# Expert output bias and scale kept in SBUF: GpSimd adds the bias, VectorE reads the scale, TensorE no longer selects them

## The chip, the cores and the metric

One Trainium2 chip, one core, one launch. The metric is the device time of one execution in microseconds (us). The kernel before has three timed executions and one that the hardware profiler recorded.

## The reference, cut to what matters

A decoder layer on 2 x 512 tokens of width 128, float32: differential self-attention, cross-attention, and a mixture of 8 experts of which each token takes its two best, each step with a residual and a layer norm. The change lies in the experts:

```
def _expert_ffn(xf, Wi_e, bi_e, Wg_e, bg_e, Wo_e, bo_e, g_e, b_e):
    h = gelu(xf @ Wi_e + bi_e) * sigmoid(xf @ Wg_e + bg_e)
    r = xf + (h @ Wo_e + bo_e)
    mu, var = mean(r), mean(square(r - mu))
    return (r - mu) * rsqrt(var + EPS) * g_e + b_e
probs = softmax(xf @ Wr + br);  topw, topi = top_k(probs, 2);  topw = topw / sum(topw)
out = sum over the two experts e of topw_e * expert_e(xf)
```

`bo_e` is the output bias and `g_e` (gamma) the scale of an expert, a row of 128 numbers each.

## The kernel before, in words

All engines run hand-written programs and meet only on semaphores; the order of instructions on each engine is the order of the code. Self-attention and cross-attention fill the first 310 us. Then comes the expert stage.

**Dispatch.** The tokens are handled in two batches of 512. For each batch VectorE computes the two experts of every token and the slot of each (`take_slots`), and GpSimd scatters the token rows to HBM with eight indirect DMAs (`scatter`), so that the rows of one expert lie together. SyncE (SP) loads them back as 15 tiles of 128 rows (`load_rows`, two DMAs: the first three tiles, then the rest). Each tile belongs to one expert. Which one stands in `tile_map`, two whole numbers per batch with one base-8 digit per tile. SP and TensorE load these words into registers (`load_places`), divide and take the rest, and so find the address of a tile's weights. The second batch is dispatched while the tiles of the first are computed.

**The loop over 30 tiles (n = 0 to 29).** In pass n TensorE does `up(n)` (8 matmuls into two PSUM banks, weights from a ring of four), its side work, the transpose of the rows of tile n+2 (`turn_rows_of`), and `down(n-2)`. ScalarE applies gelu and tanh with the input biases and copies the transposed rows. VectorE does `gated(n)` (writes `hidden`: gelu times gate) and `take_down(n-2)`. Beside the tiles VectorE also picks the experts of the second batch and writes its slot numbers (passes 3 to 7), and combines and normalises the first batch (passes 19 to 23).

**The lines of the change.** In `down(n)` TensorE first runs a selecting matmul (L1892): a column of `select`, broadcast, picks from `expert_rows` (bfloat16 parts of all experts' rows; the three parts add up to float32) the doubled output bias and the scale of the tile's expert, and puts them, the same on all 128 partitions, into the tile's PSUM bank: bias in columns 0 to 127, scale in 128 to 255. Four down matmuls (L1896; 8 passes in the trace) add the expert's output onto the bias columns. Before all this it waits until `z` of tile n-2 has left the bank. `take_down(n)` on VectorE then does four operations, each waiting for the one before: L1300 `left` = 2 x rows + PSUM, L1302 statistics, L1303 mean and variance, L1304 `z` = (`left` - mean) x scale, the scale read from PSUM. GpSimd writes `z` of the tile to HBM with an indirect DMA (`store_result`, L909), out of a ring of six. After a batch SP loads the results back in token order and VectorE combines the two experts of each token.

GpSimd's queue in this stage: the copy of the second batch's rows (L924), `store_result` 0 to 3, the scatters of the second batch (L901), `store_result` 4 to 29. SP's queue: the output weights of all experts (`wo_all`, 2 MB), the wait for the tile map, up weights 0 to 3, rows of the first batch, up weights 4 to 15, rows of the second batch, the other up weights. VectorE's queue between the loops: the second batch's norm, `read_owners(0)` (L1280 to L1282), then the tile loop.

Of the kernel before, what the change touches and what calls it, by code (L numbers as in the profile page):

```python
# [25 lines left out]
ALU = mybir.AluOpType  # L26
# [3 lines left out]
P = 128  # L30
# [52 lines left out]
SIDE_BANK, ROWS_T_BANK, DOWN_BANK = 1, 2, [6, 7]  # L83
Z_RING, XW = 6, D + 1
W_RING = 4
ROWS_LOAD, RESULTS_LOAD = 15, 20
# [68 lines left out]
def decoder_layer(nc, A, out):  # L155
    ctx = ExitStack()
    with ctx:
# [125 lines left out]
        x2_second = sb("x2_second", [P, NT, XW])  # L283
        sb("w_end", [P, (2 * NE - W_RING) * 2 * F - NT * XW])
        wo_all = sb("wo_all", [P, NE, FT, D])
# [30 lines left out]
        def rest_values(b):  # L316
# [32 lines left out]
            "squared", "squares_summed", "x1_counted", "x1_rooted", "pool_step", "proj_added", "final_scales",  # L349
            "first_ready", "stored")}  # L350
        alone_loaded = [sem(f"alone_loaded{n}") for n in range(4)]
# [17 lines left out]
        def results_stored(engine, b):  # L369

            for n in range(Z_RING):
                engine.wait_ge(z_stored[n], 16 * sum(1 for m in range(GT * (b + 1)) if m % Z_RING == n))

        def slot_index(b, t, k):
# [70 lines left out]
        def _(sp):  # L445
# [121 lines left out]
            def load_weights(n):  # L567

                if n >= W_RING:
                    sp.wait_ge(S["up_ready"], 2 * (n - W_RING + 1))  # L570
                sp.dma_start(w_ring[:, n % W_RING, :],
                             A["Wig"].rearrange("e p m f -> (e p) (m f)")[bass.ds(places_of[n] * P, P), :]).then_inc(w_loaded[n % W_RING], 16)

            sp.wait_ge(S["xpv_ready"], QT * XOB)
            sp.wait_ge(S["bias_split"], 1)
# [225 lines left out]
        def _(pool):  # L801
# [96 lines left out]
            def scatter(b, k):  # L898

                for t in range(QT):  # L900
                    nc.gpsimd.indirect_dma_start(slots[b], slot_index(b, t, k),  # L901
                                                 (x2_rows, x2_second)[k][:, b * QT + t, :], None).then_inc(scattered[b], 16)

            def store_result(n):

                b, t = divmod(n, GT)
                pool.wait_ge(S["z_ready"], n + 1)
                pool.wait_ge(S["owner_ready"], b + 1)
                nc.gpsimd.indirect_dma_start(results[b], bass.IndirectOffsetOnAxis(owner[:, b, t:t + 1], 0),  # L909
                                             z[:, n % Z_RING, :], None, bounds_check=2 * TB - 1,  # L910
                                             oob_is_err=False).then_inc(z_stored[n % Z_RING], 16)
# [18 lines left out]
            scatter(0, 1)  # L930
            second_copy(1)
            for n in range(TILES):
                store_result(n)
                if n == SCATTER_AFTER:
                    pool.wait_ge(S["slots_ready"], 2)
                    scatter(1, 0)
                    pool.wait_ge(S["second_copied"], 2)
                    scatter(1, 1)

        @block.vector  # L940
        def _(dve):
# [350 lines left out]
            def take_down(n):  # L1292

                b, t = divmod(n, GT)
                home, own = bank[DOWN_BANK[n % 2]], z[:, n % Z_RING, :]
                stats = small[:, 0, 6 * QT:6 * QT + 6]
                dve.wait_ge(S["down_ready"], n + 1)
                if n >= Z_RING:
                    dve.wait_ge(z_stored[n % Z_RING], 16 * (n // Z_RING))
                link(nc.vector.scalar_tensor_tensor(out=left[:, n % 2, :], in0=slot_rows[b][:, t, 0:D], scalar=2.0,  # L1300
                                                    in1=home[:, 0:D], op0=ALU.mult, op1=ALU.add))
                link(nc.vector.bn_stats(stats, left[:, n % 2, :]))  # L1302
                link(nc.vector.bn_aggr(own[:, D:ZW], stats))  # L1303
                nc.vector.scalar_tensor_tensor(out=own[:, 0:D], in0=left[:, n % 2, :], scalar=own[:, D:D + 1],  # L1304
                                               in1=home[:, D:2 * D], op0=ALU.subtract, op1=ALU.mult).then_inc(S["z_ready"], 1)

# [85 lines left out]
            normalise(x2[:, QT:NT, :], x2[:, QT:NT, :], QT).then_inc(S["x2_ready"], 1)  # L1392
            read_owners(0)
            for n in range(1, TILES + 2):
                if n == LOGITS_TILE:
                    take_logits(1)
# [48 lines left out]
        def _(pe):  # L1445
# [435 lines left out]
            def down(n):  # L1881
# [3 lines left out]
                if n >= 2:  # L1885
                    pe.wait_ge(S["z_ready"], n - 1)
                elif n:
                    pe.wait_ge(S["x2T_copied"], NB)
                else:
                    pe.wait_ge(S["xtr_copied"], 2 * NT)  # L1890
                    pe.wait_ge(S["wo_loaded"], 16 * 4)
                nc.tensor.matmul(home[:, 0:2 * D], select[0:96, b, t:t + 1].broadcast_to([96, P]), expert_rows[:, 2 * F:ER],  # L1892
                                 start=True, stop=False, skip_group_check=True)
                pe.wait_ge(S["hidden_done"], n + 1)
                for f in range(FT):
                    ins = nc.tensor.matmul(home[:, 0:D], hidden[:, n % 2, f * P:(f + 1) * P],  # L1896
                                           wo_flat[:, bass.ds(places_of[n] * (FT * D) + f * D, D)],
                                           start=False, stop=(f == FT - 1), skip_group_check=True)
                ins.then_inc(S["down_ready"], 1)
# [89 lines left out]
```

## Time and profile before

| what | value |
|---|---|
| timed executions | 430.14, 432.67, 435.98 us; median 432.67 |
| the profiled execution's own time | 430.22 us |
| its span, first to last instruction | 428.4 us |
| mean granted TensorE clock | 0.976 of full speed |
| TensorE busy | 386.6 us (90%) |
| VectorE busy | 290.1 us (68%) |
| ScalarE busy | 224.7 us (52%) |
| GpSimd busy | 123.4 us (29%) |

Names in the profile: PE is TensorE's matmul row, PEld its weight loads, which run beside the matmuls, DVE is VectorE, ACT is ScalarE, POOL is GpSimd, SP is SyncE. A q behind the name (SPq, PEldq) marks an instruction that the engine's sequencer handles itself: register work, a DMA issue. L1304 is line 1304 of the kernel. Times of rows in a timeline or in the chain are microseconds from the start of the span. "[0.87 <-ACT gate L770]" says that the engine had stood idle for 0.87 us and that this instruction ended it. Matmuls are pipelined: the duration of one is longer than the time by which it delays the next, and the chain of waits shows the latter. The selecting matmul writes `bank` and so do the down matmuls; the up matmuls write `duo` in even passes and `bank` in odd ones.

### The profile page before, as it was taken

How to read it: one execution, taken by the hardware profiler on the slowest of the kernel's cores; microseconds unless marked ns; L12 is line 12 of the kernel's file. 1: busy time of each engine (PE TensorE's matmuls, PEld its weight loads, DVE VectorE, ACT ScalarE, POOL GpSimd, SP SyncE). 2: the span in 40 equal slices, each digit the busy share in tenths (PEclk: the TensorE clock that was granted, in tenths of full speed). 3: DMA queues.
4: the chain of work that ended last, by engine and by line, in shares of the span. 5: the costliest groups of instructions: out<-in, count | busy, mean ns of one | idle time of the engine just before them, and what ended most of it. 6: DMA issues, size and time to landing. Idle time of an engine off the chain costs nothing.

```text
span 428.4 us, 9674 instructions
## 1 busy us (share of the span) xinstructions
PE 386.6 (90%) x3635; PEld 312.0 (73%) x3656; DVE 290.1 (68%) x754; ACT 224.7 (52%) x562; POOL 123.4 (29%) x190
## 2 busy tenths in 40 slices
PE   6797999999999989999999989999899999999910
PEld 3475666666666666866699977699889999999900
DVE  7589968888788887655475534362267975679636
ACT  3732766666666667735611125611279876777700
POOL 8200334535555534200000000042002674223420
PEclk9899999999999999999999999999999999999975
DMA  4874054250111100010000000087144678466120
GB/s 148 252 230 103 28 138 119 52 122 28 27 43 36 27 3 3 2 63 1 2 0 2 2 0 2 22 222 245 48 145 158 184 211 268 133 250 202 48 58 24
DMA packets 37822, 39.07 MB, mean 91 GB/s; under 512 B 6162, under 2 KB 32895, under 8 KB 37776
## 3 DMA queue, kind: packets, MB, share of 16 engines
q1 hardware_dynamic: 35216, 35.64, 28.6%
q0 software_dynamic: 1472, 2.13, 1.5%
q10 hardware_dynamic: 1088, 0.67, 0.6%
q8 instruction: 30, 0.49, 0.5%
q14 instruction: 16, 0.13, 0.1%
HBM read 29.47 MB, written 9.75 MB: 92 GB/s over the span
## 4 chain that ended last, share of the span: by engine, by line
PE 71%; DVE 16%; ACT 6%; issue 3%; DMA 2%; POOL 0%; SPq 0%; POOLq 0%; DVEq 0%; ACTq 0%
PE bank L1564 9%; DVE neg_max L1075 8%; PE duo L1516 7%; PE bank L1812 6%; PE bank L1549 5%; PE duo L1812 4%; PE bank L1896 4%; PE duo L1877 4%; PE bank L1877 4%; PE duo L1720 3%; PE duo L1520 2%; PE duo L1666 2%; PE bank L1481 2%; PE duo L1618 2%; PE duo L1781 2%
## 5 line engine op out<-in xcount | busy, mean ns | idle before, releaser
L687 ACT ACTIVATE probs<-bank 128x512 f32<-128x512 f32 x160 | 87.7, 599 | 47.6 <-PE bank L1549 46.7
L1075 DVE TENSOR_REDUCE neg_max<-duo 128x2 f32<-128x1024 f32 (+2 forms) x96 | 96.6, 1036 | 12.7 <-PE duo L1520 12.6
L881 POOL TENSOR_SCALAR_AFFINE_SELECT probs<-probs 128x512 f32<-128x512 f32 x64 | 40.5, 637 | 97.5 <-ACT probs L687 97.5
L909 POOL DMA_INDIRECT results<-z,owner x30 | 30.1, 1003 | 50.6 <-DVE z L1304 46.1
L1564 PE MATMUL bank<-probs,v_now 128*32 128x128 f32 (+2 forms) x896 | 41.3, 322 | 0.0
L1171 DVE TENSOR_REDUCE xneg<-duo 128x3 f32<-128x462 f32 (+1 forms) x48 | 27.0, 582 | 14.7 <-PE duo L1668 14.4
L704 ACT COPY wkv<-bank 128x512 f32<-128x512 f32 x16 | 8.6, 589 | 47.4 <-PE bank L1712 47.4
L1564 PEld LDWEIGHTS bank<-probs,v_now 128*32 128x32 f32 x896 | 23.8, 109 | 12.2 <-issue 6.2
L924 POOL COPY x_second<-x_both 128x512 f32<-128x512 f32 x2 | 1.2, 612 | 108.3 <-DVE x_both L982 108.3
L1896 PE MATMUL bank<-wo_all,hidden 128*128 x240 | 31.9, 276 | 0.5 <-DVE hidden L1289 0.5
L1289 DVE SCALAR_TENSOR_TENSOR hidden<-gate,gelu 128x512 f32<-128x512 f32 x30 | 20.8, 693 | 17.1 <-ACT gate L770 9.1
L1896 PEld LDWEIGHTS bank<-wo_all,hidden 128*128 128x128 f32 x240 | 29.2, 191 | 1.3 <-issue 0.9
L1812 PE MATMUL bank<-early,probs 128*128 128x65 f32 (+2 forms) x208 | 30.0, 284 | 0.0
L1520 PE MATMUL duo<-maskb,identb 128*128 128x128 bf16 (+2 forms) x176 | 29.8, 243 | 0.0
L1877 PE MATMUL duo<-rows_T,w_ring 128*128 128x128 f32 x240 | 29.4, 275 | 0.3 <-issue 0.3
L1877 PE MATMUL bank<-rows_T,w_ring 128*128 128x128 f32 x240 | 29.3, 275 | 0.0
L1877 PEld LDWEIGHTS duo<-rows_T,w_ring 128*128 128x128 f32 x240 | 28.0, 192 | 0.4 <-issue 0.4
L1877 PEld LDWEIGHTS bank<-rows_T,w_ring 128*128 128x128 f32 x240 | 28.0, 192 | 0.0
L1812 PEld LDWEIGHTS bank<-early,probs 128*128 128x128 f32 x208 | 27.2, 191 | 0.5
L1516 PE MATMUL duo<-x_both,stacks 128*128 128x128 bf16 (+3 forms) x120 | 23.8, 296 | 4.1 <-DVE neg_max L1075 2.5
L1516 PE MATMUL duo<-k_late,stacks 128*128 128x128 bf16 (+3 forms) x120 | 23.8, 296 | 3.5 <-DVE neg_max L1075 1.2
L1549 PE MATMUL bank<-stacks,k_late 128*128 128x128 bf16 (+2 forms) x224 | 26.6, 243 | 0.0
(263 smaller groups left out, 799.1 us busy)
## 6 DMA issues: line engine op xcount, KB each, us to landing
w_ring<-in_Wig SPq DMA_DIRECT2D x30, 512.0 KB, 4.5
stacks<-scratch SPq DMA_DIRECT2D x16, 128.0 KB, 2.2
wo_all<-in_Wo_e SPq DMA_DIRECT2D x4, 512.0 KB, 5.7
slots<-x SPq DMA_DIRECT2D x2, 967.5 KB, 7.0
scratch<-early SPq DMA_DIRECT2D x6, 256.0 KB, 3.6
scratch<-x SPq DMA_DIRECT2D x4, 256.0 KB, 2.4
x_both<-scratch SPq DMA_DIRECT2D x32, 32.0 KB, 1.9
k_late<-scratch SPq DMA_DIRECT2D x32, 32.0 KB, 2.0
```

The costliest lines, as they stand in the source:

```text
L687: nc.scalar.activation(to, source, ACT.Exp).then_inc(S["exp_done"], 1)
L881: nc.gpsimd.affine_select(out=blocks, in_=blocks, compare_op=ALU.is_ge, fill=0.0, base=0, pattern=[[0, QT], [1, P]], channel_multiplier=-1 ...
L909: nc.gpsimd.indirect_dma_start(results[b], bass.IndirectOffsetOnAxis(owner[:, b, t:t + 1], 0), z[:, n % Z_RING, :], None, bounds_check=2 * ...
L1075: nc.vector.tensor_reduce(neg_max[:, s % 2, heads[0]:heads[-1] + 1, qt], source, AX.X, ALU.max, negate=True).then_inc(S["slot_free"], 1)
L1171: nc.vector.tensor_reduce(xneg[:, t, HPC * c:HPC * c + w], bank[ring[m % QT_CHUNKS % len(ring)]][:, 0:w * KC].rearrange("p (h s) -> p h s" ...
L1516: nc.tensor.matmul(to[:, at:at + w], stacks[:, b, 0, qt * P:(qt + 1) * P], k_alone[b][:, h, 0:w], start=(at == 0), stop=False, skip_group_ ...
L1520: ins = nc.tensor.matmul(to, identb[:, :], maskb[:, :].unsqueeze(1).broadcast_to([P, each, P]), start=False, stop=True, skip_group_check=True)
L1549: ins = nc.tensor.matmul(to[:, at:at + k * P], k_alone[b][:, h, j * P:(j + 1) * P], stacks[:, b, 0, t * P:(t + k) * P], start=(at == 0), s ...
L1564: ins = nc.tensor.matmul(bank[6][32 * h:32 * h + 32, t * P:(t + k) * P], v_now[:, s % 2, j, h // 2, :], pr[s % 2][:, h, col:col + k * P], ...
L1812: ins = nc.tensor.matmul(bank[3 + c][:, at:at + 65 * heads], xprobs[:, tile, t * P:(t + 1) * P], vblock[:, NB - 1 - b, own:own + 65 * head ...
L1877: ins = nc.tensor.matmul(to[:, f * P:(f + 1) * P], w_ring[:, n % W_RING, m * F + f * P:m * F + (f + 1) * P], rows_T[:, n % 2, :], start=Tr ...
L1896: ins = nc.tensor.matmul(home[:, 0:D], hidden[:, n % 2, f * P:(f + 1) * P], wo_flat[:, bass.ds(places_of[n] * (FT * D) + f * D, D)], start ...
```

## The change

- The bias and the scale of all eight experts are loaded once, broadcast over the 128 partitions, into `expert_bc` (1 MB in SBUF). SP issues this load behind those of `wo_all`, ahead of its wait for the tile map. Where it lands and where `with_bo` lies, older tensors have been read by then.
- `tile_experts` loads the tile map into registers on GpSimd and on VectorE, once per batch; `expert_row` reads one expert's row of `expert_bc` at an address from such a register.
- GpSimd: `add_bo(n)` adds the expert's bias to the rows of tile n, into a ring of eight. Six adds are made before the first `store_result`; after that one add follows each store, six tiles ahead.
- VectorE: L1300 takes the rows with the bias in place of the rows, with one more wait (`bo_added`). L1304 takes the scale from SBUF in place of PSUM.
- TensorE: no selecting matmul. The first of the down matmuls starts the bank anew. `down(n)` waits for `left` of tile n-2 (`left_done`), no longer for its `z`.

```
+BO_RING, BO_AHEAD = 8, 6
...
+        sb("w_gap", [P, 1016])
+        expert_bc = sb("expert_bc", [P, NE * 2 * D])
+        with_bo = sb("with_bo", [P, BO_RING, D])
...
+        def tile_experts(engine, b):
+            engine.wait_ge(S["tiles_ready"], b + 1)
+            words = [engine.value_load(tile_map[0:1, b, n:n + 1], min_val=0, max_val=NE ** DIGITS - 1) for n in range(2)]
+            return [words[t // DIGITS] // NE ** (t % DIGITS) % NE for t in range(GT)]
+        def expert_row(place, k):
+            return expert_bc[:, bass.ds(place * (2 * D) + k * D, D)]
...
+            sp.wait_ge(S["exp_done"], UNITS * STEPS)
+            sp.wait_ge(S["xst_ready"], 1)
+            sp.dma_start(expert_bc[:, :].rearrange("p (e w) -> p e w", e=NE),
+                         A["bo_gamma"].unsqueeze(0).broadcast_to([P, NE, 2 * D])).then_inc(S["expert_bc_loaded"], 16)
             sp.wait_ge(S["xpv_ready"], QT * XOB)
...
+            def add_bo(n):
+                b, t = divmod(n, GT)
+                rows_ready(pool, n)
+                if n >= BO_RING:
+                    pool.wait_ge(S["left_done"], n - BO_RING + 1)
+                nc.gpsimd.tensor_tensor(with_bo[:, n % BO_RING, :], slot_rows[b][:, t, 0:D], expert_row(places_of[n], 0),
+                                        ALU.add).then_inc(S["bo_added"], 1)
...
             second_copy(1)
+            pool.wait_ge(S["expert_bc_loaded"], 16)
+            places_of = tile_experts(nc.gpsimd, 0)
+            for n in range(BO_AHEAD):
+                add_bo(n)
             for n in range(TILES):
                 store_result(n)
+                if n == GT - BO_AHEAD - 1:
+                    places_of = places_of + tile_experts(nc.gpsimd, 1)
+                if n + BO_AHEAD < TILES:
+                    add_bo(n + BO_AHEAD)
                 if n == SCATTER_AFTER:
...
-                link(nc.vector.scalar_tensor_tensor(out=left[:, n % 2, :], in0=slot_rows[b][:, t, 0:D], scalar=2.0,
-                                                    in1=home[:, 0:D], op0=ALU.mult, op1=ALU.add))
+                dve.wait_ge(S["bo_added"], n + 1)
+                nc.vector.scalar_tensor_tensor(out=left[:, n % 2, :], in0=with_bo[:, n % BO_RING, :], scalar=2.0,
+                                               in1=home[:, 0:D], op0=ALU.mult, op1=ALU.add).then_inc(S["left_done"], 1)
+                dve.wait_ge(S["left_done"], n + 1)
                 link(nc.vector.bn_stats(stats, left[:, n % 2, :]))
                 link(nc.vector.bn_aggr(own[:, D:ZW], stats))
                 nc.vector.scalar_tensor_tensor(out=own[:, 0:D], in0=left[:, n % 2, :], scalar=own[:, D:D + 1],
-                                               in1=home[:, D:2 * D], op0=ALU.subtract, op1=ALU.mult).then_inc(S["z_ready"], 1)
+                                               in1=expert_row(places_of[n], 1), op0=ALU.subtract, op1=ALU.mult).then_inc(S["z_ready"], 1)
...
             read_owners(0)
+            dve.wait_ge(S["expert_bc_loaded"], 16)
+            places_of = tile_experts(nc.vector, 0)
             for n in range(1, TILES + 2):
+                if n == GT:
+                    places_of = places_of + tile_experts(nc.vector, 1)
...
                 if n >= 2:
-                    pe.wait_ge(S["z_ready"], n - 1)
+                    pe.wait_ge(S["left_done"], n - 1)
...
-                nc.tensor.matmul(home[:, 0:2 * D], select[0:96, b, t:t + 1].broadcast_to([96, P]), expert_rows[:, 2 * F:ER],
-                                 start=True, stop=False, skip_group_check=True)
                 pe.wait_ge(S["hidden_done"], n + 1)
                 for f in range(FT):
                     ins = nc.tensor.matmul(home[:, 0:D], hidden[:, n % 2, f * P:(f + 1) * P],
                                            wo_flat[:, bass.ds(places_of[n] * (FT * D) + f * D, D)],
-                                           start=False, stop=(f == FT - 1), skip_group_check=True)
+                                           start=(f == 0), stop=(f == FT - 1), skip_group_check=True)
```

## Rows read from the trace of the kernel before

**Rows 1.** Busy time by stretch: PE, PEld, DVE, ACT, POOL; clock, DMA share, GB/s

```profile
280.00:290.00 10.00, 10.00 (x85) 9.73 (x85) 5.79 (x26) 1.07 (x2) 6.02 (x6) 1.00 0.82 206
355.00:365.00 10.00, 9.73 (x84) 9.25 (x84) 5.70 (x17) 6.22 (x26) 3.22 (x4) 1.00 0.81 280
385.00:393.00 8.00, 8.00 (x72) 7.74 (x70) 7.31 (x32) 6.17 (x26) 1.95 (x2) 1.00 0.67 209
```

**Rows 2.** Chain that ended last, in order of time: start, us, what (one pass)

```profile
344.95 0.11 PE bank L1892
345.06 0.89 PE bank L1896 x8
345.95 1.79 PE bank L1877 x16
```

**Rows 3.** Groups by line and shape from 315 us on: busy us, mean ns

```profile
L1892 PE MATMUL bank<-expert_rows,select 96*128 96x256 bf16 x30 | 8.2, 275 | 0.6 <-DVE z L1304 0.6
```

**Rows 4.** Timeline, VectorE and TensorE, 376 to 400 us

```profile
376.68 0.69 DVE L1289 SCALAR_TENSOR_TENSOR hidden<-gate,gelu 128x512 f32<-128x512 f32 x1 [1.54 <-PE bank L1896]
...
392.08 0.28 DVE L1300 SCALAR_TENSOR_TENSOR left<-late_rows,bank 128x128 f32<-128x128 f32 x1
...
393.35 0.28 PE L1892 MATMUL bank<-expert_rows,select 96*128 96x256 bf16 x1 [0.31 <-DVE z L1304]
...
397.85 0.69 DVE L1289 SCALAR_TENSOR_TENSOR hidden<-gate,gelu 128x512 f32<-128x512 f32 x1
...
399.32 0.35 DVE L1304 SCALAR_TENSOR_TENSOR z<-left,z,bank 128x128 f32<-128x128 f32 x1
```

**Rows 5.** Register work of the sequencers, by line: ns min/median/max, first and last start

```profile
L564 SPq TENSOR_LOAD <-tile_map x4: 264/297/475, 285.6 to 345.8; - x4
...
L571 SPq FUSED_REGOPS  x30: 95/126/172, 287.0 to 393.0; - x30
...
L1896 PEldq FUSED_REGOPS  x120: 46/46/165, 319.3 to 408.4; - x120
```

**Rows 6.** Groups by line and shape, GpSimd

```profile
L403 POOL TENSOR_TENSOR outputs<-wqT,small 128x128 f32<-128x128 f32 x4 | 1.5, 416 | 0.1
```

**Rows 7.** Timeline, GpSimd at 319 us; then VectorE's line 1281 by itself

```profile
319.13 0.61 POOL L924 COPY x_second<-x_both 128x512 f32<-128x512 f32 x1 [26.65 <-DVE x_both L982]
...
L1281 DVE SCALAR_TENSOR_TENSOR v_now<-first_rows,v_now x1: 585/585/585, 319.2 to 319.2; 128x15 f32<-128x15 f32 x1
L1281 DVE SCALAR_TENSOR_TENSOR v_now<-late_rows,v_now x1: 180/180/180, 365.2 to 365.2; 128x15 f32<-128x15 f32 x1
```

**Rows 8.** The first batch's rows (`first_rows`): who reads and loads them

```profile
L1860 PE MATMUL duo<-columns,first_rows x15: 272/273/308, 309.2 to 350.9; 128*128 128x128 f32 x15
...
L551 SPq DMA_DIRECT2D first_rows<-slots x2: 383/949/1515, 295.9 to 296.3; - x2
...
DMA to landing us min/median/max: 3.1/4.5/5.9
```

**Rows 9.** Timeline to the second batch's first transpose; then that load's landing times

```profile
329.23 0.69 DVE L1289 SCALAR_TENSOR_TENSOR hidden<-gate,gelu 128x512 f32<-128x512 f32 x1 [0.87 <-ACT gate L770]
...
336.11 0.17 DVE L1259 CAST slots_i<-v_now 128x8 int32<-128x8 f32 x1
...
351.14 0.92 SPq L551 DMA_DIRECT2D late_rows<-slots  x2
...
354.54 0.33 PE L1860 MATMUL duo<-columns,late_rows 128*128 128x128 f32 x1
...
DMA to landing us min/median/max: 2.9/4.8/6.7
```

**Rows 10.** Timeline, VectorE at the end of the tile loop

```profile
409.31 0.29 DVE L1300 SCALAR_TENSOR_TENSOR left<-late_rows,bank 128x128 f32<-128x128 f32 x1 [0.30 <-PE bank L1896]
```

**Rows 11.** Timeline, the second batch's logits on VectorE and their exponentials on ScalarE

```profile
323.85 0.19 DVE L1205 TENSOR_TENSOR gatew<-gatew,v_now 128x32 f32<-128x32 f32 x1
...
325.42 0.23 ACT L718 ACTIVATE gatew<-gatew 128x32 f32<-128x32 f32 x1
```

More of the change, by code:

```diff
@@ L283, in decoder_layer @@
         x2_second = sb("x2_second", [P, NT, XW])
-        sb("w_end", [P, (2 * NE - W_RING) * 2 * F - NT * XW])
+        sb("w_gap", [P, 1016])
+        expert_bc = sb("expert_bc", [P, NE * 2 * D])
+        with_bo = sb("with_bo", [P, BO_RING, D])
+        sb("w_end", [P, (2 * NE - W_RING) * 2 * F - NT * XW - 1016 - NE * 2 * D - BO_RING * D])
         wo_all = sb("wo_all", [P, NE, FT, D])
@@ L349, in decoder_layer @@
             "squared", "squares_summed", "x1_counted", "x1_rooted", "pool_step", "proj_added", "final_scales",
-            "first_ready", "stored")}
+            "first_ready", "stored", "expert_bc_loaded", "bo_added", "left_done")}
         alone_loaded = [sem(f"alone_loaded{n}") for n in range(4)]
@@ L1972 @@
         "beta": a[ff + "beta"],
+        "bo_gamma": np.concatenate([a[ff + n] for n in ("bo", "gamma")], axis=1),
         "tri_ones": np.stack([np.triu(np.ones((P, P)), 1), np.ones((P, P))], axis=1).astype(ml_dtypes.bfloat16),
```

## The prediction

> **What bounds the kernel now.** I read the page's strips first, then the busy times by stretch, the chain of waits, and last the timeline of the expert stage. The change acts only from about 316 us on, in the loop over 30 expert tiles, so that stage alone sets what it is worth. There TensorE is busy without a break: 9.73 of 10 us from 355 on, 8.00 of 8 from 385 on, while VectorE is at 5.70 in the first of these stretches and at 7.31 in the second [rows 1]. So TensorE is the bound, and in places VectorE is close behind it. The chain of waits shows one tile as a row of TensorE pieces: 0.11 us for the selecting matmul, 0.89 for the down matmuls, 1.79 for the up matmuls, and a transpose of about 0.1 [rows 2]; a plain tile takes about 2.9 us. After the last tile some 18 us remain, gather, combine and norm, which the change leaves alone.
>
> I call the down matmuls of tile n "down n", and so on, n from 0 to 29. The profiled execution took 430.22 us (span 428.4); the three timed runs have a median of 432.67. 2% of that, 8.7 us, is about what a measurement of this kernel can tell from no change. All sums below are shifts against the profiled execution.
>
> **TensorE loses 30 selecting matmuls.** Their group reads 8.2 us busy, 275 ns each [rows 3], but that is pipelined; in the chain each holds the path for 0.11 us [rows 2]. 30 x 0.11 = 3.3 us is the most that can come from here. Down n now waits for `left` of tile n-2 and no longer for its `z`, which comes three operations later. In the trace that wait ended late in one place: down 23 started 0.31 us late for `z` [rows 4].
>
> **VectorE gains an address computation per tile.** The scale is read at an address that depends on the tile's expert. The trace before shows no such operation on VectorE. Its nearest row is SyncE, which decodes the same digits for its weight loads: 126 ns, from 95 to 172; TensorE's repeated, shorter form takes 46 [rows 5]. The computation inherits the wait for the mean, so it starts only when BATCH_NORM_AGGREGATE is done, and `z` is dispatched behind it. I take 0.2 us per tile, the SyncE row with something for the dispatch, and bounds of 0.05 (TensorE's) and 0.3. The `z` operation itself, now with two SBUF operands, I leave at its length. The wait for `bo_added` costs nothing as long as GpSimd is six tiles ahead. VectorE also loads the two words of the tile map, twice. SyncE's loads take 297 ns each [rows 5], with a decoding like the above some 0.9 us a time for the two. The second time, at tile 15, falls before 365 us, where VectorE is idle for some 40% [rows 1]. The first comes right at the start.
>
> **GpSimd gains 30 adds.** Its only row of this kind and shape is 416 ns [rows 6]. GpSimd itself has room: it is busy 3.22 of 10 us in plain tiles [rows 1], and the add and its address take some 0.6 us of a tile's 2.9. What counts is what an add does to VectorE. At 319.13 us a GpSimd COPY ran for 0.61 us, and a VectorE operation with two SBUF inputs of only 15 columns, begun at 319.19, took 585 ns and ended with it; the same operation later, with GpSimd free of such work, took 180 [rows 7]. So an add can hold VectorE's `hidden`, and now `z` too, for up to 0.42 us. The Trainium skill, "GPSIMD Engine Reference", section "Key points", says that the engine contends with VectorE instructions that have two SBUF inputs; by it the 416 ns of an add are to be counted on VectorE, and moving the scale from PSUM to SBUF puts `z` among the operations that are held, which speaks against the change; counted in full it gives the second rival's sum. The rows above agree. An add that falls beside `left` or a wait holds nothing, so I take 0.25 us per tile, an estimate, with bounds of 0 and 0.42, and count it only where VectorE has no idle time.
>
> **The new 1 MB load.** It sits on SP's queue behind the output weights, where SP next waits for the tile map. It can push the first up weights and the token rows. The rows were issued by 296.3 and took up to 5.9 us, so they landed by about 302; TensorE first touches them at 309.2 [rows 8]. At the 206 GB/s moved between 280 and 290 us [rows 1] 1 MB takes 5 us, which fits in the 7 of cover. Cost nothing; without that cover, up to 5 us minus the slack.
>
> **Where the gain would end: the second batch's rows.** This is the step that is late next. VectorE is full from 329.23, where it last waited (0.87 us, for ScalarE) [rows 9], until it writes the slot numbers of the second batch, at 336.28. That releases GpSimd's eight scatters and, once they landed, SP's load of the rows at 351.14, 2.9 us to landing: 354.04. TensorE transposes the first of them at 354.54 [rows 9]. So only 0.50 us of slack is there, and TensorE would come 8 x 0.11 = 0.88 us earlier (downs 3 to 10). Meanwhile VectorE has two more address computations (2 x 0.2) and about three adds (3 x 0.25) in that stretch: 1.15 us later. Rows land at 355.19, and the first transpose moves from 354.54 to there: **+0.65 us**. With the low bounds (0.1 us) the rows are there at 354.14: -0.4. With the high ones, and the 0.9 us of the first load on top (which the 0.87 us wait at 329 otherwise swallows), +2.3.
>
> **Downs 11 to 17**, with VectorE idle for some 40% [rows 1], pay in full: 7 x 0.11 = **-0.77**.
>
> **Tiles 18 to 27.** From 376.68, where VectorE last waited for TensorE, it is full until 399.67: it finishes the first batch's combine and norm beside the tiles. Down 23 needs `left` 21, which ended at 392.36; TensorE was ready at 393.04 and, held by `z` 21, began the down matmuls at 393.46 [rows 4]. New: four address computations (0.8) and four adds (1.0) come before it, so `left` 21 ends at 394.16: 0.7 late, and the selects saved up to there are gone. Tiles 25 to 27 give back 0.33, since the adds have ended by then and a tile needs of VectorE 1.82 us (from 397.85 to 399.67 [rows 4]) plus 0.2, less than TensorE's 2.8. **+0.4** (from -1.3 with the low bounds, where the wait for `z` goes too, to +1.45).
>
> **The tail.** Down 27 releases `left` 27; from there `z` 27, `hidden` 29, `left` 28, `z` 28, `left` 29 and `z` 29 follow each other on VectorE, in that order of the program. `left` 29 waited 0.30 us for down 29 [rows 10], which covers the computation of `z` 28; those of `z` 27 and `z` 29 count: **+0.4** (0.1 to 0.6). The selects of downs 28 and 29 stand in the shade of `hidden` 29 and give nothing.
>
> **Sum:** 0.65 - 0.77 + 0.4 + 0.4 = +0.7 us, that is 430.9 against 430.22; the bounds add up to -2.4 and +3.6. The profiled execution is near the lowest of its three runs (430.14 to 435.98); on their median the same shift gives 433.4. I predict the middle, 432.2, and no difference that can be measured.
>
> **Rivals.**
> - *The saving gets through* (20%): adds miss VectorE's two-input operations and the address computation costs 0.05. For it: VectorE has 2.8 - 1.82 = 1.0 us to spare in a plain tile, and down waits for less. Against it: the 0.50 us of slack at the second batch's rows stands even so. -2.4 us: 427.8, or 430.3 on the median.
> - *VectorE is held by every add* (17%): the add delays it by the full 0.42 and the address by 0.3. For it: the 585 ns row. Against it: `left` reads PSUM, and between tiles VectorE waits. It decides in the two stretches where VectorE is full: +3.6 us, 433.8, or 436.3 on the median, slower than before. To bound every tile, these extras would have to pass the 1.0 us to spare; each 0.1 us beyond would then cost 3 us, and beyond 1.3 us per tile it is over 2%.
> - *A slow start* (10%): if VectorE's and GpSimd's first loads and the six adds made ahead keep the second batch's logits back beyond 325.42, where ScalarE takes their exponentials [rows 11], the activations of tile 4 wait, and TensorE with them, microsecond for microsecond. VectorE had them ready at 324.04, 1.4 us before; with loads twice as long as SyncE's, +1.5 to +2 on the sum: 433.
>
> **How the numbers follow.** The forecast has 53%. The range, 427.5 to 437, takes in the low bound from the profiled run and the high one from the median, since either may be the level of the next runs. Faster by over 2% would need more than twice all the selects: 3%. Slower by over 2% is the far end of the second rival, or a stall that I don't see: 7%. Within 2%: 90%.
>
> **What would show it.** Right: no selecting matmul, a plain tile at about 2.8 us; a wait of TensorE of 1 to 2 us for the second batch's rows, and the scatters starting about 1 us later against the tile loop; `z` beginning about 0.2 us later behind its aggregate; `hidden` or `z` of 0.7 to 1.1 us beside a GpSimd add; a wait of TensorE for `left` near 390. Wrong: TensorE unbroken from tile 3 to tile 27 (the first rival), VectorE full in plain tiles (the second), or ScalarE waiting for the logits (the third).

## The result, and the profile after

The changed kernel is slower by half a per cent: 433.39 us median against 431.20 (21 executions of each), a ratio of 1.0053 with an interval of 1.0034 to 1.0072. That is inside 2%, so "same" by that bound, but it is not nothing: some +2.2 us, where I had forecast +0.7 and called it unmeasurable.

The profiled execution took 434.39 us (span 432.4, before 428.4). Of these 4.0 us, 1.12 lie ahead of everything that the change touches. In both kernels TensorE's granted clock is at half for a while near 20 us; in this execution it stayed there longer. First the stretches of the kernel before, then of the changed one (busy PE, PEld, DVE, ACT, POOL; granted clock, DMA share, GB/s):

```profile
22.00:24.00 2.00, 2.00 (x9) 1.71 (x9) 1.14 (x2) 0.94 (x3) 0.00 (x0) 0.89 0.49 127
24.00:26.00 2.00, 1.81 (x14) 1.17 (x13) 1.66 (x4) 0.98 (x2) 0.00 (x0) 1.00 0.38 118
```

```profile
22.00:24.00 2.00, 2.00 (x6) 1.55 (x6) 1.05 (x2) 0.60 (x1) 0.00 (x0) 0.50 0.34 100
24.00:26.00 2.00, 2.00 (x8) 1.39 (x7) 0.85 (x2) 0.79 (x2) 0.00 (x0) 0.70 0.46 123
```

The shift of matching instructions is +1.16 us at 29 us and still +1.12 at 312: the new 1 MB load, which took 9.6 us to land instead of the 5 that I had reckoned, cost nothing all the same. So I measure from the first up matmul on, which starts at 312.13 us before and at 313.25 after, and call the rest of the span *the stage*. Starts of up matmuls by the timeline, counted from there:

| stretch of the stage | before | after | shift | my term |
|---|---|---|---|---|
| to up 14 (second batch's rows) | 44.02 | 45.69 | +1.67 | +0.65 |
| up 14 to up 20 (plain tiles) | 20.27 | 19.61 | -0.66 | -0.77 |
| up 20 to up 29 (VectorE full) | 26.66 | 28.13 | +1.47 | +0.4 |
| up 29 to the end (tail) | 25.31 | 25.71 | +0.40 | +0.4 |
| stage | 116.26 | 119.14 | +2.88 | +0.7 |

Two terms came out about as worked out; the two in which VectorE is full are off by a microsecond each. (My -0.77 was for seven selects; six of them lie between up 14 and up 20.)

**Where TensorE waits now.** What TensorE waited for in the stage, before (us in total, times, longest):

```profile
PE bank L1727 <- DVE x_both L982: 0.8, 1, 0.8
PE bank L1892 <- DVE z L1304: 0.6, 2, 0.3
PE bank L1896 <- DVE hidden L1289: 0.5, 1, 0.5
PE duo L1877 <- issue: 0.3, 1, 0.3
PE duo L1860 <- ACT rows_T L752: 0.2, 1, 0.2
```

And after, with the timeline of the pieces that waited:

```profile
PE bank L1935 <- DVE left L1336: 3.7, 4, 1.5
PE duo L1901 <- ACT rows_T L770: 1.0, 1, 1.0
PE duo L1943 <- DVE gates_T L1347: 0.9, 1, 0.9
PE bank L1768 <- DVE x_both L1017: 0.8, 1, 0.8
PE duo L1918 <- issue: 0.8, 1, 0.8
```

```profile
352.76 0.38 PE L1943 MATMUL duo<-columns,v_now 128*8 128x128 f32 x2 [0.86 <-DVE gates_T L1347]
...
356.71 0.33 PE L1901 MATMUL duo<-columns,late_rows 128*128 128x128 f32 x1
356.98 1.15 PE L1935 MATMUL bank<-wo_all,hidden 128*128 x8
358.94 2.02 PE L1918 MATMUL duo<-rows_T,w_ring 128*128 128x128 f32 x16 [0.81 <-issue]
...
389.64 1.15 PE L1935 MATMUL bank<-wo_all,hidden 128*128 x8 [0.67 <-DVE left L1336]
...
393.05 1.15 PE L1935 MATMUL bank<-wo_all,hidden 128*128 x8 [0.35 <-DVE left L1336]
...
397.19 1.15 PE L1935 MATMUL bank<-wo_all,hidden 128*128 x8 [1.09 <-DVE left L1336]
...
411.95 0.37 PE L1935 MATMUL bank<-wo_all,hidden 128*128 x1 [1.54 <-DVE left L1336]
```

The selecting matmuls are gone, and a plain pass is down to 2.79 us (0.89 for the down matmuls, 1.79 for the up matmuls, 0.11 for a transpose). In their place stand a wait for the copied gates at 352.76, a longer gap before up 14 (0.81 us, in which TensorE's own sequencer reads the tile map; 0.27 before), and three waits put down to `left` between 389 and 398, 2.11 us together, where the kernel before had one of 0.31 [rows 4]. A wait of TensorE for the second batch's rows is not among them: their load is issued at 353.83 and takes 2.8 us to land, so the rows are there at 356.63, and the transpose that needs them starts at 356.71.

**VectorE, per tile.** The register work and the scale operation of line 1341, then the groups of `hidden` and of GpSimd's adds, from 313 us on (busy us, mean ns):

```profile
L1341 DVEq FUSED_REGOPS  x30: 130/170/209, 324.9 to 414.0; - x30
L1341 DVE SCALAR_TENSOR_TENSOR z<-left,z,expert_bc x30: 350/352/592, 325.1 to 414.2; 128x128 f32<-128x128 f32 x30
...
  DVE z L1340: 7.9, 30
```

```profile
L1324 DVE SCALAR_TENSOR_TENSOR hidden<-gate,gelu 128x512 f32<-128x512 f32 x30 | 22.2, 744 | 11.3 <-PE bank L1935 5.9 <-ACT gate L788 3.7 <-issue 1.5
```

```profile
L928 POOL TENSOR_TENSOR with_bo<-first_rows,expert_bc 128x128 f32<-128x128 f32 x15 | 8.1, 551 | 1.2 <-issue 1.0
L928 POOL TENSOR_TENSOR with_bo<-late_rows,expert_bc 128x128 f32<-128x128 f32 x15 | 7.1, 476 | 0.3
```

The address computation itself takes 0.17 us, and `z` starts 7.9/30 = 0.26 us behind its aggregate, where it was 0.04 before. Undisturbed, `z` takes the 0.35 us that it took out of PSUM. An add takes 476 to 551 ns (416 in [rows 6]). What one does to VectorE is seen at 403 us, on GpSimd and on VectorE:

```profile
403.08 0.47 POOL L928 TENSOR_TENSOR with_bo<-late_rows,expert_bc 128x128 f32<-128x128 f32 x1
```

```profile
402.87 0.35 DVE L1341 SCALAR_TENSOR_TENSOR z<-left,z,expert_bc 128x128 f32<-128x128 f32 x1 [0.23 <-DVE z L1340]
403.13 0.98 DVE L1324 SCALAR_TENSOR_TENSOR hidden<-gate,gelu 128x512 f32<-128x512 f32 x1
```

`hidden`, begun inside the add, took 0.98 us instead of 0.69. The two stretches in which VectorE never waits for another engine begin and end so, the first up to the second batch's slot numbers, the other up to `left` of tile 21:

```profile
330.77 0.69 DVE L1324 SCALAR_TENSOR_TENSOR hidden<-gate,gelu 128x512 f32<-128x512 f32 x1 [0.74 <-ACT gate L788]
...
338.92 0.17 DVE L1294 CAST slots_i<-v_now 128x8 int32<-128x8 f32 x1
...
378.82 0.69 DVE L1324 SCALAR_TENSOR_TENSOR hidden<-gate,gelu 128x512 f32<-128x512 f32 x1 [0.95 <-PE bank L1935]
...
396.71 0.27 DVE L1336 SCALAR_TENSOR_TENSOR left<-with_bo,bank 128x128 f32<-128x128 f32 x1
```

They take 8.32 and 18.16 us, where they took 7.05 [rows 9] and 15.68 [rows 4].

**The start.** VectorE's and ScalarE's timeline where the loop begins; behind them the register work of line 381:

```profile
320.30 0.58 DVE L1316 SCALAR_TENSOR_TENSOR v_now<-first_rows,v_now 128x15 f32<-128x15 f32 x1
320.92 0.18 DVE L1317 CAST owner<-v_now 128x15 int32<-128x15 f32 x1
322.55 1.56 DVE L1324 SCALAR_TENSOR_TENSOR hidden<-gate,gelu 128x512 f32<-128x512 f32 x2 [1.45 <-issue]
```

```profile
323.33 1.14 ACT L782 ACTIVATE gelu<-bank,bias_cols 128x128 f32<-128x128 f32 x4 [1.66 <-DVE hidden L1324]
...
326.97 0.23 ACT L736 ACTIVATE gatew<-gatew 128x32 f32<-128x32 f32 x1
```

```profile
L381 DVEq TENSOR_LOAD <-tile_map x4: 301/306/558, 321.0 to 365.6; - x4
```

VectorE stands still for 1.45 us while it reads and decodes the map. ScalarE's activations wait for `hidden`, and the exponentials of [rows 11] come at 326.97: with the 1.12 us taken off, 0.43 late. TensorE then waits 0.98 us for ScalarE's copy of the rows at 330.98 (0.22 before); this is the 1.0 us of `rows_T` in its list.

### The profile page after: what moved, and what is told of

Read it like the earlier page. It is cut to its first block, busy times and chain, and to the rows that moved or that the text cites. A ratio compares the mean times of both kernels' runs of the same rounds, so it can differ in the third digit from the quotient of the medians.

```text
span 432.4 us, 9810 instructions
## 1 busy us (share of the span) xinstructions
PE 387.2 (90%) x3626; PEld 310.2 (72%) x3626; DVE 293.2 (68%) x754; ACT 224.6 (52%) x562; POOL 139.7 (32%) x220
## 4 chain that ended last, share of the span: by engine, by line
PE 70%; DVE 18%; ACT 5%; issue 4%; DMA 2%; DVEq 1%; POOL 0%; SPq 0%; POOLq 0%; ACTq 0%
PE bank L1605 9%; DVE neg_max L1110 8%; PE duo L1557 7%; PE bank L1853 6%; PE bank L1590 5%; PE bank L1935 4%; PE duo L1853 4%; PE bank L1918 4%; PE duo L1918 4%; PE duo L1761 3%; PE duo L1561 2%; PE duo L1707 2%; PE bank L1522 2%; PE duo L1659 2%; PE bank L1753 2%
## 5 line engine op out<-in xcount | busy, mean ns | idle before, releaser
L936 POOL DMA_INDIRECT results<-z,owner x30 | 31.9, 1065 | 35.5 <-DVE z L1341 32.6
L1324 DVE SCALAR_TENSOR_TENSOR hidden<-gate,gelu 128x512 f32<-128x512 f32 x30 | 22.2, 744 | 11.3 <-PE bank L1935 5.9
L1557 PE MATMUL duo<-x_both,stacks 128*128 128x512 bf16 (+3 forms) x128 | 25.5, 302 | 3.6 <-DVE neg_max L1110 2.4
L1557 PE MATMUL duo<-k_late,stacks 128*128 128x512 bf16 (+3 forms) x128 | 25.5, 302 | 2.7 <-DVE neg_max L1110 1.7
```

The costliest lines, as they stand in the source:

```text
L1557: nc.tensor.matmul(to[:, at:at + w], stacks[:, b, 0, qt * P:(qt + 1) * P], k_alone[b][:, h, 0:w], start=(at == 0), stop=False, skip_group_ ...
```

## The experiments

My theory after the result: three late feeders hold TensorE, each at the same two places. They are (a) the *address* computed behind every aggregate, (b) GpSimd's *adds*, and (c) the *loads* of the tile map, on VectorE at the start and on TensorE before up 14. The rivals gave the loss to one of the three. Each edit below undoes one of them in the changed kernel. The ratios are to the kernel before on the same chip, with 95% intervals; the stage is from the one profiled execution of each kernel, and so carries no interval. The ratios rest on 12 executions of a run (e5: 7, the changed kernel itself: 21).

| run | edits | up 14 at | up 14 to end | stage, us | ratio |
|---|---|---|---|---|---|
| kernel before | | 44.02 | 72.24 | 116.26 | 1 |
| changed kernel | none | 45.69 | 73.45 | 119.14 | 1.0053 [1.0034, 1.0072] |
| e1 | a | 45.64 | 76.64 | 122.28 | 1.0046 [1.0017, 1.0074] |
| e9, same kernel | a | 45.68 | 73.36 | 119.04 | one execution, 433.73 us |
| e2 | b | 44.27 | 72.63 | 116.90 | 1.0017 [0.9983, 1.0051] |
| e3 | no adds, no bias | 44.22 | 72.12 | 116.34 | 0.9991 [0.9963, 1.0020] |
| e4 | c | 43.95 | 73.35 | 117.30 | 1.0000 [0.9973, 1.0027] |
| e6 | b, c | 43.00 | 72.59 | 115.59 | 0.9966 [0.9947, 0.9985] |
| e10 | a, c | 43.66 | 71.99 | 115.65 | 0.9996 [0.9972, 1.0019] |
| e11 | a, b | 44.40 | 70.87 | 115.27 | 0.9984 [0.9963, 1.0005] |
| e5 | a, b, c | 42.90 | 70.85 | 113.75 | 0.9929 [0.9904, 0.9954] |
| e7 | before, TensorE's map read early | 43.49 | 72.18 | 115.67 | 0.9967 [0.9947, 0.9986] |
| e8 | a, c, bias selected on TensorE | 43.85 | 71.50 | 115.35 | 0.9961 [0.9945, 0.9977] |
| e12 | a, TensorE's map read early | 47.47 | 72.67 | 120.14 | 1.0014 [0.9992, 1.0036] |

**Edit a, the address beside the aggregate** (e1, e9). The wait moves from the register work to the operation that needs it:

```diff
-                link(nc.vector.bn_aggr(own[:, D:ZW], stats))
-                nc.vector.scalar_tensor_tensor(out=own[:, 0:D], ...
+                count[0] += 1
+                nc.vector.bn_aggr(own[:, D:ZW], stats).then_inc(S["dve_step"], 1)
+                ins = nc.vector.scalar_tensor_tensor(out=own[:, 0:D], ...
+                ins.wait_op(S["dve_step"], count[0], "sem-ge")
+                ins.then_inc(S["z_ready"], 1)
```

> The wait for the aggregate is put on the scale operation itself instead of on the register computation ahead of it, so that VectorE's sequencer can compute the address while the aggregate still runs; all else is as in the changed kernel, which stood at 1.0053 of the kernel before (+2.2 us). Theory A (the 0.26 us of address computation behind each aggregate is the larger cost): the scale operation begins some 0.05 us after the aggregate, VectorE is 8 x 0.25 = 2 us less late at 348 us, TensorE's wait of 0.86 us for the copied gates at 352.76 goes, and the time falls by 1.5 to 2.5 us against the changed kernel, to a ratio of 0.9995 to 1.002. Theory B (GpSimd's adds, which hold VectorE, are the larger cost): the gap closes, but the held operations stay, and the time falls by less than 0.7 us, ratio 1.0035 or more.

The edit did what it should: `z` now begins about 0.06 us behind its aggregate, and the wait for the gates at 352 us is gone (up 13 begins 1.39 us earlier in the stage than in the changed kernel). But the time stayed. In the trace of e1 TensorE, early now, meets the second batch's rows and the map read; the timeline, and the stretches around it, with columns as above (the granted clock is the third number from the end):

```profile
355.65 0.33 PE L1904 MATMUL duo<-columns,late_rows 128*128 128x128 f32 x1 [1.23 <-DMA late_rows<-slots]
355.95 1.15 PE L1938 MATMUL bank<-wo_all,hidden 128*128 x8
357.91 3.75 PE L1921 MATMUL duo<-rows_T,w_ring 128*128 128x128 f32 x16 [0.81 <-issue]
```

```profile
354.00:356.00 2.00, 0.77 (x6) 0.41 (x4) 0.38 (x1) 1.16 (x5) 1.69 (x3) 1.00 0.93 253
356.00:358.00 2.00, 1.19 (x9) 1.03 (x9) 0.79 (x2) 0.27 (x1) 1.76 (x3) 0.79 1.15 336
358.00:360.00 2.00, 2.00 (x10) 2.00 (x11) 1.44 (x6) 0.00 (x0) 1.81 (x3) 0.50 1.03 410
```

The sixteen up matmuls take 3.75 us instead of 1.95: as the second of the two waits began, the granted clock fell to half (1.2 instead of 2.4 GHz; it is 1.00 from 357.0 to 357.1 us and 0.50 from 357.2 on), and it stayed there until about 367 us. So neither theory's number can be read from this run; the same kernel, executed once more:

> The kernel of the first run (address beside the aggregate, nothing else) looked at once more, since its profiled execution had TensorE's granted clock at half from 357 to 367 us, behind waits of 1.23 us for the second batch's rows and 0.81 us for the map. If the clock does not fall this time, the stage shows what the address alone gives: up 14 at 45.6 us as before, since the rows come no earlier, and from there to the end 71.7 to 73.0 us against 73.45 in the changed kernel; 71.7 if the address counts as in the pair of later runs (1.74 us), 73.0 if the adds hide most of it.

The clock fell again, 0.3 us into the second wait and for a shorter time: up 14 took 3.41 us, 1.46 too long. Without that, up 14 to the end would be 71.9 us, near the 71.7 expected of an address that counts in full. That the rows come no earlier is confirmed: up 14 at 45.68. VectorE does write the second batch's slot numbers earlier (25.4 us into the stage instead of 25.84), but the load of the rows is issued at 40.5 to 40.6 us as in the changed kernel; where the 0.4 us is lost I did not follow up.

**Edit b, the adds elsewhere** (e2), and no adds (e3, which reads the bare rows, so that the bias is missing):

```diff
-BO_RING, BO_AHEAD = 8, 6
+BO_RING, BO_AHEAD = 16, 15
...
-            second_copy(1)
             pool.wait_ge(S["expert_bc_loaded"], 16)
             places_of = tile_experts(nc.gpsimd, 0)
             for n in range(BO_AHEAD):
                 add_bo(n)
+            second_copy(1)
             for n in range(TILES):
                 store_result(n)
...
+                for m in BO_AT.get(n, ()):
+                    add_bo(m)
```

> GpSimd makes the 15 adds of the first batch before 319 us and those of the second two at a time at tiles 10 to 17, with a ring of 16 buffers; none is left beside the stretches where VectorE is full (329 to 348 and 376 to 404 us). Theory B (adds are the larger cost): some 0.5 us of held operations in the first stretch and 1.8 us in the second go, and the time falls by 1.5 us or more, to a ratio of 1.002 or less. Theory A (address computation): the operations of the full stretches are back at their own lengths, but the time falls by 1 us at most, ratio 1.003 or more.

> GpSimd's adds are left out, and the output bias with them; VectorE reads the rows themselves. This is the price of all adds, with nothing in their place. Theory B: the time falls by 1.5 us or more, as in the run with early adds or a little more. Theory A: by 1 us at most. If it falls clearly further than with early adds, the early adds cost something where they now stand.

The adds cost 2.2 us of the stage (119.14 to 116.90), and leaving them out altogether gives only 0.56 more. The ratios fall by 0.0036 and 0.0062 with intervals about as wide. By the stage, "at most 1 us" falls; but the next run gives back nearly as much without touching the adds.

**Edit c, the loads early** (e4):

```diff
+            places_of = tile_experts(nc.vector, 0)
             add_projection(1)
...
             dve.wait_ge(S["expert_bc_loaded"], 16)
-            places_of = tile_experts(nc.vector, 0)
...
-                if n == GT - 1:
-                    places_of = places_of + load_places(1)
                 if n < TILES:
                     up(n)
+                if n == GT - 2:
+                    places_of = places_of + load_places(1)
```

> VectorE reads the tile map before it adds the second batch's projection, where it waits for TensorE anyway, and TensorE reads the second half of its map behind the issue of the up matmuls of tile 13 instead of behind down 11. Theory C (the loads are the larger cost): the wait of ScalarE at the second batch's exponentials (0.76 us in TensorE's shifts at 329 us) and the longer gap before up 14 (0.54 us) go, and the time falls by 1.2 us or more, ratio 1.0025 or less. Theories A and B: the first is given back at the gate copy at 352 us, where VectorE is still late by its own work, and the time falls by 0.3 to 0.8 us, ratio 1.0035 to 1.0045.

1.84 us of the stage, nearly all of it (1.74) before up 14: more than any theory of mine but the third gave it. So no one suspect explains the loss of 2.88 us: the adds or the loads, undone alone, each give back most of it, the address, undone alone, next to nothing (0.1 us in e9, with the clock's fall in it).

**All three, and each left out in turn.**

> All three edits together: address computed beside the aggregate, adds outside the full stretches, loads of the tile map in idle time. From the first up matmul to the last instruction the profiles of before and of the changed kernel take 116.26 and 119.14 us. Theory (three late feeders, any one of which holds TensorE at the second batch's rows): with all three gone the rows are there by 42.0 us of the stage, up 14 begins at about 43.1 instead of 45.69 (44.02 before), nothing holds TensorE in tiles 18 to 27, and the stage takes 113.8 to 114.8; time 1.5 to 2.5 us below the kernel before, ratio 0.994 to 0.9965. Rival (the saving of the selects has nowhere to go): the stage comes out at 116 or more, ratio 0.999 or more.

> As the run of all three edits, but with the address computed behind the aggregate, as in the changed kernel; beside that run it prices the address alone, with the other two hindrances gone. If the address matters only where VectorE is full: 0.2 us per tile over three tiles before the slot numbers (rows 0.6 us later) and over seven tiles from 18 on, some 1 us in all: ratio 0.997 to 0.999. If it never comes through because VectorE has room: the same as the run of all three within 0.3 us.

> Address beside the aggregate and loads early, the adds where the change put them; against the run of all three it prices the adds with the other two gone. If the three costs simply add up, the adds cost some 1.7 us, as between the run with early loads and the run with early adds and loads: stage 115.3 to 115.8, ratio 0.996 to 0.998. If VectorE, freed of the address, has room for the held operations, they cost 0.7 us or less: stage under 114.5, ratio below 0.995.

> Address beside the aggregate and adds outside the full stretches, loads where the change put them; against the run of all three it prices the loads with the other two gone. If the costs add up, the loads cost 1.3 us: up 14 at 44.2, stage 115.0 to 115.4, ratio 0.996 to 0.998. If the time lost before up 14 is made good later, stage under 114.4, ratio below 0.995.

With all three the saving comes through: 428.8 us against 431.91, a ratio of 0.9929, better than both kernels; the stage was expected at 113.8 to 114.8 and takes 113.75. The ratio is better than the 0.994 that was the best expected. In its timeline nothing is left between the gates and up 14, and of the waits of TensorE for `left` two remain:

```profile
353.61 0.71 PE L1954 MATMUL duo<-beta,gates_T 8*128 8x128 f32 x4
354.32 0.33 PE L1905 MATMUL duo<-columns,late_rows 128*128 128x128 f32 x1
354.63 1.15 PE L1939 MATMUL bank<-wo_all,hidden 128*128 x8
355.62 1.95 PE L1922 MATMUL duo<-rows_T,w_ring 128*128 128x128 f32 x16
...
391.88 1.15 PE L1939 MATMUL bank<-wo_all,hidden 128*128 x8 [0.49 <-DVE left L1337]
...
406.22 1.15 PE L1939 MATMUL bank<-wo_all,hidden 128*128 x8 [1.32 <-DVE left L1337]
```

```profile
L1325 DVE SCALAR_TENSOR_TENSOR hidden<-gate,gelu 128x512 f32<-128x512 f32 x30 | 20.9, 696 | 13.7 <-ACT gate L789 7.1 <-PE bank L1939 6.4
L1343 DVE SCALAR_TENSOR_TENSOR z<-left,z,expert_bc 128x128 f32<-128x128 f32 x30 | 10.6, 353 | 1.8
```

`hidden` is back at 696 ns (744), and the idle time before `z` at 1.8 us in all (7.9). Taken back singly from this kernel, by the stages: the address 115.59 - 113.75 = 1.84 us, nearly all of it (1.74) from up 14 on; the adds 115.65 - 113.75 = 1.90, of it 1.14 there; the loads 115.27 - 113.75 = 1.52, all before up 14. Their sum, 5.26, is close to the whole way from the changed kernel, 119.14 - 113.75 = 5.39. So by the stages the three costs add up, and what e6 was expected to show of the address (some 1 us) was too little: in all the pairs without a fallen clock the address is worth 1.63 to 1.84 us. The adds come out as expected for costs that add up (1.7), the loads a little above (1.3). By the ratios (0.9966 without edit a, 0.9984 without c, 0.9996 without b, against 0.9929 with all) each edit counts too, but the order is another: the adds cost the most, then the loads, then the address. The ratios of e10 and e11 came out above the 0.998 that was expected at most, that of e6 just below its 0.997. With intervals of 0.0019 to 0.0025 to either side, and e10 and e11 on another chip than e5 and e6, the ratios do not confirm the single sizes.

**What of this is not the change's.** The same early map read in the kernel before:

```diff
-                if n == GT - 1:
-                    places_of = places_of + load_places(1)
                 if n < TILES:
                     up(n)
+                if n == GT - 2:
+                    places_of = places_of + load_places(1)
```

> The kernel before, with nothing but TensorE's second read of the tile map moved behind the issue of the up matmuls of tile 13. The gap of 0.27 to 0.43 us before up 14 goes; downs 14 to 17 keep it, and it is given back at down 23, which waited 0.31 us for the scale operation: 0 to -0.4 us, ratio 0.999 to 1.000. It tells how much of the gain of the run of all three edits has nothing to do with the change.

More than expected: 0.9967, which is 1.4 us, while the profiled stages show 0.59 (116.26 to 115.67). It was not given back at down 23: from up 14 to the end the two take 72.18 and 72.24 us. So of the 0.71% that the run of all three gains, about half has nothing to do with the selects (by the stages less: 0.59 of 2.51 us); beside this kernel (430.39 us, same chip) the repaired change stands 1.6 us lower.

**The bias on TensorE, the scale from SBUF** (e8):

```diff
+                nc.tensor.matmul(home[:, 0:D], select[0:96, b, t:t + 1].broadcast_to([96, P]), expert_rows[:, 2 * F:2 * F + D],
+                                 start=True, stop=False, skip_group_check=True)
...
-                                           start=(f == 0), stop=(f == FT - 1), skip_group_check=True)
+                                           start=False, stop=(f == FT - 1), skip_group_check=True)
```

> TensorE selects the bias alone (128 columns instead of 256), VectorE reads the scale from SBUF with the address computed beside the aggregate, GpSimd adds nothing, loads early. If a selecting matmul costs by its columns, it holds TensorE 0.055 us, 30 of them 1.6 us: the stage is 1 to 1.6 us longer than with all three edits, ratio 0.9975 to 1.000. If GpSimd's adds still cost something where they now stand, it comes within 0.5 us of that run.

The stage is 1.60 us longer than with all three edits, as expected, but not for the reason given, and the ratio is better than the 0.9975 that was the best expected. From up 15 to up 20 five passes take 16.51 us here, 16.51 in the kernel before with its 256 columns, and 15.96 without any selecting matmul: 0.11 us per pass at either width. The group of the narrow selects:

```profile
L1927 PE MATMUL bank<-expert_rows,select 96*128 96x128 bf16 x30 | 6.6, 221 | 0.0
```

Its 221 ns (275 in [rows 3]) are shorter, yet the path does not get shorter.

**The clock** (e12). Edit a with TensorE's half of edit c:

> The kernel of the first run (address beside the aggregate) with one more edit: TensorE's second read of the tile map behind the issue of the up matmuls of tile 13; VectorE's loads and GpSimd's adds stay where the change put them. In both looks at the first run TensorE waited 1.2 to 1.3 us for the rows and 0.8 us for the map, and its granted clock fell to half right behind, which cost up 14 alone 1.5 us or more. If the fall comes of the two waits together, this kernel keeps the one for the rows, loses the one for the map, and the clock stays at full: up 14 at 44.6 us of the stage, the stage at 116.3 to 116.8, ratio 0.998 to 1.001. If the wait for the rows alone is enough, the clock falls as before, and the stage is 117.5 or more, ratio 1.002 or more.

Not settled. The clock fell again (to half from 358 us, at the end of the wait, to about 361), but this time the rows took 4.6 us to land instead of 2.8 (why, no run shows), and TensorE waited for them once and long:

```profile
358.06 0.47 PE L1904 MATMUL duo<-columns,late_rows 128*128 128x128 f32 x1 [3.16 <-DMA late_rows<-slots]
358.37 2.07 PE L1938 MATMUL bank<-wo_all,hidden 128*128 x8
```

It shows that the map read is not needed for the fall, not what a wait of 1.2 us alone would do. Its ratio, 1.0014, lies between what the two expectations gave.

## Why the prediction was wrong

Wrong in its main statement: the sum of +0.7 us was +2.88 in the profile and +2.2 on the medians, and it can be measured. The kinds of cost were named rightly, but the loads of the tile map were put at nothing for a reason that does not hold, and an add was priced too low where VectorE is full. By its steps:

- *TensorE loses the selects*: right, 0.11 us per pass, -0.66 over six plain passes.
- *The address, 0.2 us per tile*: measured 0.26 - 0.04 = 0.22 us more idle time before each `z`. e1 shows where the price lies: not in the computation, which stays at 0.17 us, but in the wait that it inherited. The Trainium skill, "Perfetto Trace Analysis", section "Per-engine timelines", says that an instruction of the sequencer waits for its semaphore there and then runs, while an engine's instruction waits in a queue of its own and lets the sequencer go on. The traces agree: 0.26 us with the wait on the register work, 0.06 with it on `z`.
- *The adds, 0.25 us per tile*: right in kind, too low in size, and this step failed too. An average over adds that hold something and adds that fall beside a wait does not fit a stretch in which VectorE never waits for another engine. In the first such stretch, with two adds and not three, VectorE's operations ran 0.79 us longer than before (the sum of three at 0.25, but 0.39 each). In the second, with four adds, they ran 1.56 us longer, again 0.39 each. Without any adds (e3) the second stretch takes 16.61 us instead of 18.16.
- *The loads of the tile map*: costed at nothing because VectorE waits 0.87 us at 329.23 anyway [rows 9]. This step failed. That wait is one for ScalarE, and ScalarE had itself been held by VectorE's 1.45 us at the start; the wait moved along with it (the fifth `hidden` starts 17.52 us into the stage instead of 17.10). The rival "slow start", at 10%, was thus at work as a part of the sum. And TensorE's own second read of the map was in no term at all: 0.27 us of "issue" before up 14 was all that showed of it, since the rows landed while TensorE was still busy with other matmuls. The 0.50 us of slack that I named was also the cover of that read; with the slack used up, the gap became 0.81. Undone in the kernel with the other two edits, the loads are worth 1.52 us.
- *Second batch's rows, +0.65*: the slot numbers were written 1.69 us later in the stage (25.84 instead of 24.15) where I had 1.15: 1.27 came in the stretch that I had priced, 0.42 from the start. The first transpose of their tiles came 1.04 us late in the stage, and the map read on top of it made +1.67. The rows themselves show as a wait of TensorE only in runs with edit a (1.23 us in e1, 1.31 in e9, 0.76 in e10); in the changed kernel it had first been held for the copied gates, by the same late VectorE.
- *Tiles 18 to 27, +0.4*: four address computations and four adds do come before `left` 21, but they cost 2.48 us (15.68 to 18.16) instead of 1.8. Down 23 begins 1.6 us later in this stretch instead of 0.7, and of that 0.1 us is given back behind it instead of 0.33: +1.47.
- *The tail, +0.4*: +0.40. It takes 25.2 to 25.4 us in the runs with edit a and 25.6 to 25.8 in the changed kernel's other runs, so it is the address, as worked out.

Of the signs that I listed, the later scatters (1.7 us instead of 1), the later `z`, the held `hidden` and the wait for `left` near 390 are in the trace; the wait of TensorE for the rows is not. The rival "VectorE is held by every add" (+3.6) came nearest in its number, and its 0.42 us per add is close to the 0.39 measured where VectorE is full; but e4, without any change to the adds, gives 1.84 us back, so it is not the whole explanation.

## What to carry to other kernels

When an operand moves from a fixed place to one found by a register, look at which instruction carries the semaphore: register work ahead of the operation takes the wait over and runs behind it, unless the wait is put on the operation itself. When a step has slack, ask what else lives in that slack; here half a microsecond covered both the rows and a sequencer's read. And where an engine never waits, price a disturbance at what it costs when it hits: an average that allows for misses (0.25 us per add) was too low in such a stretch (0.39).

## What the runs showed that I had not expected

- The selecting matmul costs its 0.11 us at 256 and at 128 columns (e8).
- TensorE's granted clock fell from full to half inside the stage when TensorE had waited 1.23 us, worked for 1.45 us and just begun to wait again (e1; alike in e9), and at the end of one wait of 3.16 us (e12). In the changed kernel's profile, with waits of 0.86 and 0.81 us and 5.4 us of matmuls between them, it did not fall, nor in e10's with one wait of 0.76 us. A kernel that brings TensorE earlier to a late transfer can lose by it: the longer fall in e1 makes its stage 3.2 us longer than that of the same kernel in e9.
- Reading one word of the map takes a sequencer 0.3 us, and VectorE's first one 0.56.
- Moving TensorE's map read gave the kernel before 1.4 us on the medians where its profile shows 0.59; why it is more was not tried.
